# Position-bias corner of the row maxima: from flip products on TensorE to a fused addition on VectorE

### Which function is being tuned?

```python
qkv = (x @ qkv_w + qkv_b).reshape(Bw, Nw, 3, nh, dh)
q, k, v = (qkv[:, :, 0], qkv[:, :, 1], qkv[:, :, 2])
attn = jnp.einsum('bnhd,bmhd->bhnm', q * scale, k)
rel_idx = coords[:, None] - coords[None, :] + (Nw - 1)
bias = jnp.transpose(rpb_table[rel_idx], (2, 0, 1))
attn = jax.nn.softmax(attn + bias[None], axis=-1)
out = jnp.einsum('bhnm,bmhd->bnhd', attn, v).reshape(Bw, Nw, Cd)
```

### What does the change do?

The three flip products for tile 0 of the scores by query go. The bias differences, still in fp32, are stored 128 times over in DRAM, and each head loads a 128 x 128 square of them, one column shifted from row to row, into a new ring. For tile 0 VectorE takes the maximum over the first 896 columns, and a second instruction adds the square to the last 128 columns and takes their maximum. GpSimd joins the two maxima of tile 0 by a minimum of the negated values, ahead of its split. The flip products of the scores by key stay, with their own load.

```diff
@@ scratch and tiles
+    d_scratch = nc.dram_tensor("bias_rows", [G, P, FW], fp32).ap()
...
+        d_ring = sb("d_ring", [P, RING, P], fp32)
+        corner_s = sb("corner_s", [P, P], fp32)
+        corner_max = sb("corner_max", [P, 2], fp32)
...
-        N_OPERANDS = 5
+        N_OPERANDS = 6
@@ transfers
+            sp.wait_ge(d_ready, 1)
+            for b in range(B):
+                sp.dma_start(d_scratch[NH * b:NH * b + NH, :, :],
+                             f_diff[:, :].rearrange("h (o w) -> h o w", o=1).to_broadcast([NH, P, FW])
+                             ).then_inc(f_stored, 16)
             sp.wait_ge(f_ready, 1)
...
                 sp.dma_start(x_ring[:, u, :, :],
                              bass.AP(tensor=f_g.tensor, offset=f_g.offset, ap=[[1, P], [FW, PARTS], [1, P]])
+                             ).then_inc(operands[u], 16)
+                d_g = d_scratch[ds(g, 1), :, :]
+                sp.dma_start(d_ring[:, u, :],
+                             bass.AP(tensor=d_g.tensor, offset=d_g.offset + (P - 1), ap=[[FW - 1, P], [1, P]])
                              ).then_inc(operands[u], 16)
...
-                    sp.wait_ge(f_stored, 16 * B)
+                    sp.wait_ge(f_stored, 2 * 16 * B)
@@ GpSimd
-            after(gp.tensor_scalar(f_diff[:, P:P + RPB], rpb_s[:, :], rpb_s[:, 0:1], None, ALU.subtract))
+            gp.tensor_scalar(f_diff[:, P:P + RPB], rpb_s[:, :], rpb_s[:, 0:1], None, ALU.subtract).then_inc(d_ready, 1)
+            pool.wait_ge(d_ready, 1)
...
             def split_maxima(g2, v):
                 g = g2 * 2 + v
+                k = g * 4
+                pool.wait_ge(s1_reduced[0], g * (NT // 2) + 1)
+                pool.sem_inc(corner_seen, 1)
+                gp.tensor_scalar(nmax[:, v, 0:1], nmax[:, v, 0:1], corner_max[:, v:v + 1], None, ALU.min
+                                 ).then_inc(max_seq, 1)
                 pool.wait_ge(s1_reduced[0], g * (NT // 2) + NT // 2)
                 pool.wait_ge(s1_reduced[1], g * (NT // 2) + NT // 2)
                 pool.wait_ge(max_turned[v], g2 + 1)
-                k = g * 3
+                pool.wait_ge(max_seq, k + 1)
@@ VectorE
-            def row_max(g, s, par):
+            def row_max(g, s, par, u):
...
                 bank = S1A + 2 * (s % 2)
-                V.tensor_reduce(nmax[:, par, s:s + 1], ps[:, bank:bank + 2, :].rearrange("p a n -> p (a n)"),
-                                AX, ALU.max, negate=True).then_inc(s1_reduced[s % 2], 1)
+                scores = ps[:, bank:bank + 2, :].rearrange("p a n -> p (a n)")
+                if s:
+                    V.tensor_reduce(nmax[:, par, s:s + 1], scores, AX, ALU.max, negate=True
+                                    ).then_inc(s1_reduced[s % 2], 1)
+                    return
+                V.tensor_reduce(nmax[:, par, 0:1], scores[:, 0:T - P], AX, ALU.max, negate=True)
+                V.tensor_tensor_reduce(corner_s[:, :], scores[:, T - P:T], d_ring[:, u, :], -1.0, -LOWEST, ALU.add,
+                                       ALU.min, corner_max[:, par:par + 1]).then_inc(s1_reduced[0], 1)
@@ TensorE
-                          k_ring[rows, u, HALF * j:HALF * (j + 1)], start=True, stop=(s > 0 or j == 0))
+                          k_ring[rows, u, HALF * j:HALF * (j + 1)], start=True, stop=True)
...
             def scores_lower(g, s, u):
-                bank = S1A + 2 * (s % 2)
-                last = scores_by_query(g, s, u, 0)
-                if s == 0:
-                    for i in range(PARTS):
-                        last = mm(ps[:, bank + 1, HALF - P:HALF], flip_b[:, :], x_ring[:, u, i, :],
-                                  start=False, stop=(i == PARTS - 1))
-                last.then_inc(s1_ready, 1)
+                scores_by_query(g, s, u, 0).then_inc(s1_ready, 1)
```

More of the change, by code:

```diff
@@ L202, in vit_tower_kernel @@
         f_stored = sem("f_stored")
+        d_ready = sem("d_ready")
+        corner_seen = sem("corner_seen")
         folded = sem("folded")
@@ L597, in split_maxima @@
                                     for m in (nmax[:, v, :], max_rest[:, v, :], zeros[:, :]))
-                step(1, gp.tensor_tensor(p0, full, zero, ALU.add))
-                step(2, gp.tensor_tensor(rest, full, p0, ALU.subtract))
-                step(3, gp.tensor_tensor(p1, rest, zero, ALU.add))
+                step(2, gp.tensor_tensor(p0, full, zero, ALU.add))
+                step(3, gp.tensor_tensor(rest, full, p0, ALU.subtract))
+                step(4, gp.tensor_tensor(p1, rest, zero, ALU.add))
                 gp.tensor_tensor(p2, rest, p1, ALU.subtract).then_inc(max_split, 1)
@@ L956, in first_maxima @@
                 for i in range(a, z):
-                    row_max(i // NT, i % NT, i // NT)
+                    row_max(i // NT, i % NT, i // NT, i // NT)
             first_maxima(0, 2)
@@ L1007, in attend_dve @@
                                 dve.wait_ge(max_split, g + 1)
-                            row_max(g + 2, s, u % 2)
+                            row_max(g + 2, s, u % 2, (u + 2) % RING)
                         if s == 0 and not (last and u == RING - 1):
```

### Where does the old version spend its time?

How to read it: one execution, slowest core, us unless ns; L and a number is a source line. 1 busy time by engine, 2 the same in 40 slices (tenths; PEclk the granted TensorE clock), 3 DMA queues, 4 the chain that set the end, 5 groups by cost and what they waited for, 6 DMA issues and landing times.

```text
span 569.6 us, 12948 instructions
## 1 busy us (share of the span) xinstructions
PE 530.0 (93%) x4234; PEld 181.8 (32%) x4234; DVE 456.6 (80%) x528; ACT 353.9 (62%) x624; POOL 84.8 (15%) x194
## 2 busy tenths in 40 slices
PE   7999898558999999999999999999998988999996
PEld 6233332211333333333333333333332632232221
DVE  2558678778999999999999999999998366775653
ACT  1011212324888898888989889898887356345442
POOL 9721010204010100101000010100103330210100
PEclk9999999865999999999999999999999679999999
DMA  7910368363232332323223232222342000100000
GB/s 271 225 28 2 90 197 253 92 192 93 60 87 74 85 81 61 84 71 85 77 69 84 63 88 74 78 79 58 89 136 74 12 9 15 39 0 20 18 20 18
DMA packets 51095, 46.33 MB, mean 81 GB/s; under 512 B 26265, under 2 KB 39034, under 8 KB 51066
## 3 DMA queue, kind: packets, MB, share of 16 engines
q1 hardware_dynamic: 51066, 45.94, 29.4%
HBM read 29.75 MB, written 16.17 MB: 81 GB/s over the span
## 4 chain that ended last, share of the span: by engine, by line
PE 69%; DVE 5%; DMA 1%; issue 1%; ACT 1%; SPq 1%; DVEq 0%; ACTq 0%
PE ps L1393 25%; PE ps L1305 13%; PE ps L1378 13%; PE ps L1556 5%; PE ps L1530 5%; PE ps L1410 2%; DVE nmax L865 2%; PE ps L1382 1%; PE ps L1319 1%; DVE probs L1137 1%; PE ps L1543 1%; PE ps L1435 1%; DMA maxima<-max_t 1%; SPq L412 1%; PE ps L1553 1%
## 5 line engine op out<-in xcount | busy, mean ns | idle before, releaser
L740 ACT ACTIVATE probs<-ps 128x512 f32<-128x512 f32 x512 | 278.1, 597 | 66.5 <-PE ps L1378 56.6
L865 DVE TENSOR_REDUCE nmax<-ps 128x1 f32<-128x1024 f32 x256 | 301.9, 1218 | 18.9 <-PE ps L1305 10.0
L1393 PE MATMUL ps<-probs,v_ring 128*32 128x256 f32 x2048 | 166.6, 398 | 0.0
L1305 PE MATMUL ps<-k_ring,q_ring 48*128 48x512 bf16 x512 | 103.3, 400 | 7.0 <-DVE nmax L865 6.8
L1378 PE MATMUL ps<-q_ring,k_ring 51*128 51x512 bf16 x512 | 104.1, 389 | 5.2 <-DMA q_ring<-maxima 1.4
L1305 PEld LDWEIGHTS ps<-k_ring,q_ring 48*128 48x128 bf16 x512 | 24.7, 93 | 113.8 <-issue 98.8
L1393 PEld LDWEIGHTS ps<-probs,v_ring 128*32 128x32 f32 x2048 | 40.7, 108 | 62.7 <-issue 37.9
L1137 DVE TENSOR_TENSOR probs<-probs,ps 128x1024 f32<-128x1024 f32 x32 | 39.0, 1220 | 25.4 <-PE ps L1543 20.1
L759 ACT ACTIVATE probs<-ps,wide_w 128x1024 f32<-128x1024 f32 x32 | 35.3, 1113 | 33.7 <-PE ps L1530 31.5
L886 DVE SCALAR_TENSOR_TENSOR gated<-ps,v_s,gamma_sb 128x1024 f32<-128x1024 f32 x32 | 40.8, 1281 | 15.4 <-PE ps L1227 14.9
L598 POOL TENSOR_TENSOR max_p<-nmax,zeros 128x8 bf16<-128x8 f32 x32 | 6.4, 200 | 283.2 <-DVE nmax L865 260.1
(11 more groups left out here) (162 smaller groups left out, 343.7 us busy)
## 6 DMA issues: line engine op xcount, KB each, us to landing
k_ring<-qk_parts SPq DMA_DIRECT2D x64, 96.0 KB, 2.4
q_ring<-qk_parts SPq DMA_DIRECT2D x64, 96.0 KB, 2.4
gamma_sb<-gamma_t SPq DMA_DIRECT2D x4, 1024.0 KB, 11.3
v_padded<-v_pad SPq DMA_DIRECT2D x4, 1024.0 KB, 5.6
v_ring<-v_padded SPq DMA_DIRECT2D x32, 128.0 KB, 3.2
outputs<-o_t SPq DMA_DIRECT2D x32, 128.0 KB
qk_parts<-qk_h SPq DMA_DIRECT2D x8, 384.0 KB, 4.4
x_ring<-bias_parts SPq DMA_DIRECT2D x32, 96.0 KB, 3.1
```

What stands on the lines that cost most here:

```text
L740: A.activation(probs[:, s % 4, HALF * j:HALF * (j + 1)], ps[:, key_bank(s, j), :], ACT.Exp).then_inc(exp_done[j], 1)
L865: V.tensor_reduce(nmax[:, par, s:s + 1], ps[:, bank:bank + 2, :].rearrange("p a n -> p (a n)"), AX, ALU.max, negate=True).then_inc(s1_redu ...
L1305: return mm(ps[:, bank + j, :], q_ring[rows, u, P * s:P * (s + 1)], k_ring[rows, u, HALF * j:HALF * (j + 1)], start=True, stop=(s > 0 or j ...
L1393: last = mm(ps[VC * j:VC * (j + 1), PVB, 0:2 * P], v_ring[:, u, m, :], probs[:, m % 4, 2 * P * j:2 * P * (j + 1)], start=(m == 0), stop=(m ...
```

### How fast was the old version?

| what | before |
|---|---|
| median of 3 runs | 569.81 us |
| profiled execution | 571.41 us, span 569.6 us, mean granted clock 0.959 |
| busy over the span: TensorE, VectorE, ScalarE, GpSimd | 530.0, 456.6, 353.9, 84.8 us |
| chain that ended last | TensorE 69%, VectorE 5%, transfers 1%, ScalarE 1% |
| row maxima on VectorE (L865) | 256, 301.9 us |
| GpSimd writes the bias differences (L550) | at 27.8 us |

### Faster or slower?

Run time went up by 5.9%.

The changed kernel takes 603.04 us (median of 4 runs, 600.33 to 606.85) against 569.5 us before (4 runs, 569.07 to 570.99). The ratio is 1.0592, with a 95% interval from 1.0547 to 1.0638: it is 6% slower, where 563 us was forecast. The profiled execution took 606.85 us; its span is 605.1 us, its mean granted clock 0.919.

The account below looks back on a forecast made before the run. TensorE was taken to set the attention's pace at about 10.05 us a head, VectorE close behind; saving 0.23 us a head over 30 heads, 7 us, with the rest off the path, gave 563 us (560 to 567 in 8 cases of 10).

Parts of the forecast that it names:

- the store lies off the path: Ahead of the attention: the 4 MB store of bias rows can start at 28 us, with transfer engines then nearly idle.
- the gain in the loop: Attention loop: three flip products fewer free 0.34 us a head on TensorE; 0.23 counted on, 7 us over 30 heads.
- VectorE's price: Attention, tile 0: maximum over 896 columns plus fused operation over 128 take 1.40 us, 0.18 us more than before.
- The way to a slower kernel: Attention: fused operation takes about 0.9 us instead of 0.31, VectorE's head 10.2 us, kernel near 575 us; slower by over 0.3%: 0.07.
- the extra load: Attention: the extra 64 KB load a head lies off the path, joining transfers that take 28% of the stage.
- GpSimd's minimum: Attention, tile 0: off the path, run while GpSimd waits for tile 7, in a stage where it is busy 8 of 100 us.

### Why was the prediction wrong?

The main cause of the 6% is the new store of bias rows ahead of the attention. It writes 4 MB, 128 copies of each row, from 8 neighbouring partitions at 49 GB/s, and it held the one queue that issues all transfers of this kernel for some 86 us (from 28 to 114). The store of the first query and key parts, which was issued at 64.7 us before, was issued at 114.0, though the parts had been written since 62.7; ScalarE, VectorE and TensorE waited in a chain behind it, TensorE did nothing at all for 39.5 us (from 87.4 to 126.9), and the first split of maxima in the attention came 42.5 us late. With the store kept and the old flip products put back, the kernel took 612.3 us, beside 573.05 for the kernel before on the same chip. With the whole change but the same store read from partitions 0, 4, ... 28 instead of 0 to 7, it took 562.2 us there, and the store ran at 193 GB/s. Apart from eight small loads of the table in place of one, it differs by these partitions alone from the changed kernel, which took 603 us, measured beside the 569.5 of the kernel before.

- **Wrong: that the store lies off the path.** The prediction said that the new store could start at 28 us, when the transfer engines go quiet, and put its cost at nothing. That is where a transfer begins, not how long it lasts or what queues behind it. There were 64.7 - 28 = 37 us to spare, so by estimate 4 MB needed at least 113 GB/s; the store ran at 49. In the trace of the kernel before transfers reached 192 GB/s from 64 to 90 us, but those were over 48 partitions and more, and no large one was read from 8; the step took the quiet engines for a fast store.
- **Not weighed: which partitions the source lies on.** Eight neighbours gave 49 GB/s and eight partitions four apart 193, with about half of the transfer engines busy both times; 128 partitions gave up to 344. A quarter of the bytes from the eight neighbours went at 51 GB/s as well, and did no harm, since it ended before 64.7 us.
- **Right, with its size: the gain in the loop.** The flip products were to give back 0.34 us a head and VectorE's extra work to eat 0.1 of it, 7 us in all. The 31 heads between the first and the last split took 309.6 us instead of 317.8, 8.2 us less, 0.26 a head, with the slow store as with the fast ones (309.6 to 310.2); with the flip products put back they took 317.5.
- **Nearly right: VectorE's price.** Estimated were 1.40 us for tile 0, 0.31 of it for the fused operation. Measured were 1.455 us: 1,091 ns for the 896 columns, and 281 for the fused operation plus 83 for a second instruction that reads its accumulator. That is 0.24 us more than the old maximum instead of 0.18; from start to start, where instructions overlap at their ends, it is some 0.15 (1.29 us against 1.14). The way to a slower kernel that the prediction named, a fused operation of 0.9 us, did not happen.
- **Right: the extra load; not tested by itself: GpSimd's minimum.** Both were said to be off the path. The load of 64 KB a head changed nothing: with it and the old arithmetic the heads kept their time (317.5 us for 31). The minimum took 0.30 us a head, and TensorE has no wait for GpSimd; VectorE's wait for GpSimd's split grew from 0.4 us at most to 4.9 in all, from 140 to 410 us. No run takes the minimum away and leaves the rest.

The Trainium skill, page "SBUF — State Buffer", section "Door 1: The DMA port swizzle (why `[64,N]` ≈ `[32,N]`)", says that a transfer's bandwidth hangs on how many of 16 ports its partitions reach, where four neighbouring partitions share one, with up to 27.2 GB/s for each. By its table partitions 0 to 7 reach two ports and partitions 0, 4, ... 28 eight, by estimate from that page 54 and 218 GB/s; the traces agree, with 49 and 193. The page "DMA: Bandwidth & Descriptors" of the Trainium skill, section "Why a DMA increments its semaphore by 16 and not by 1", says that a transfer runs on the largest number of engines up to 16 that divides the slowest dimension of its source and that of its destination, 8 here; the traces agree roughly, with 0.45 to 0.54 of 16 engines busy, 7.2 to 8.6.

That one gap of TensorE, 39.5 us, is nearly as long as the whole delay of 42.5. The first operand loads also wait until the bias rows are stored, but by the chain of work that wait did not end last: the rate fell from 48 GB/s to 24 from 116 to 118 us, as the slow store ran out, and the loads began at 129.3 us, when a store of the first image's query and key parts had landed (129.2). What stays open: the store on another engine's queue was not tried, so the times of issue and the chain of waits speak for the blocked queue, and not a run. By which path the neighbouring partitions hold each other up is not shown by these runs either, only that spreading them lifts the rate. Nor was it measured by itself what the clock at half speed cost.

### What carries over to other kernels?

Price a new transfer by its rate, the slack before what stands behind it in the same queue, and the partitions that it is read from; "the engines are idle then" is none of the three. A small table that is to be copied many times should be read from partitions that lie apart, or from all of them: here the choice of eight others turned 6% slower into 2% faster, each against the runs of the kernel before beside it. And look at the start of a kernel as hard as at its loop: a gain of 8 us over 31 heads was lost five times over in one store.

### What did the runs show of the hardware?

The same store ran at 49 GB/s from eight neighbouring partitions and at 193 from eight that lie four apart; the prediction did not reckon with such a gap. The share of busy transfer engines said nothing of the limit: it was 0.45 in the slow store, with 6.8 GB/s for each busy one, and 0.54 in the fast one, with 22.3. And the issuing queue itself blocks: an issue of 12 KB took 22.00 us behind the 1 MB stores, where four of them took 1.31 us together in the kernel before, so a slow transfer is felt by whatever is issued behind it on that queue, however small.
